# An audio tower on one core: the tokens of a pair stand in 374 columns without a gap, stored packed, and the shared dense part runs over 31 tiles of 384 tokens and one of 64

## The diff under test

An item has 187 columns and a pair 374 without a gap. The second item's 59 tail tokens are its first ones, so the tails of both items are the 118 neighbouring columns 128 to 245, and the second item's main tokens are columns 246 to 373. Queries, the tails' transposes and the weighted sums run over these columns. A mask column multiplied in takes the place of copies to separate halves of the partitions. The stores in DRAM and the output are packed; the store of h is issued as two transfers after the copy of the transposed rows, with a semaphore for each of two buffers. The dense stage runs over tiles of the packed stores. The diff, cut to its core:

```diff
-HALF = 192
+HALF = TOK
 COLS = 2 * HALF
-RT = COLS // 128
+RT = -(-COLS // 128)
+PADDED = RT * 128
 M1 = TOK - 128
+TAILS = 2 * M1
+MAIN2 = 128 + TAILS
...
+DENSE = -(-TOKENS // PADDED)
+LAST = TOKENS - (DENSE - 1) * PADDED
 BASES = 4
-FIRST_ROWS = PAIRS - 6
+FIRST_ROWS = DENSE - 6
...
+def dense_cols(k):
+
+    return LAST if k == DENSE - 1 else PADDED
+
+
+def pairs_of(k):
+
+    return -(-(k * PADDED + dense_cols(k)) // COLS)
...
-        xnT = [sb(f"xnT{i}", [128, COLS]) for i in range(2)]
+        xnT = [sb(f"xnT{i}", [128, 2 * MAIN2]) for i in range(2)]
         QX = HEADS * COLS
-        qx = [wide[:, i * QX:i * QX + QX].rearrange("p (h b n) -> p h b n", h=HEADS // 2, b=2) for i in range(2)]
+        qx = [wide[:, i * QX:i * QX + QX].rearrange("p (i b n) -> p i b n", i=HEADS // 2, b=2) for i in range(2)]
...
-        pT0 = sb("pT0", [128, HEADS, 2, HALF])
-        pT0_flat = pT0[:, :, :, :].rearrange("p h b n -> p (h b n)")
+        pT0_flat = sb("pT0", [128, HEADS * PADDED])[:, :]
+        pT0 = pT0_flat.rearrange("p (h n) -> p h n", h=HEADS)[:, :, 0:COLS].rearrange("p h (b n) -> p h b n", b=2)
         pT1 = sb("pT1", [128, HEADS, HALF])
-        oT = sb("oT", [128, 2, COLS])
+        oT = sb("oT", [128, 2, 2 * MAIN2])
...
+        def tails_of(cols):
+
+            return cols[:, 128:MAIN2]
...
+        def mains_of(cols):
+
+            return cols.rearrange("p (b n) -> p b n", b=2)[:, :, 0:128]
...
-        h2_store = nc.dram_tensor("h2_store", (PAIRS * COLS, D), F32, kind="Internal").ap()
-        xn2T_store = nc.dram_tensor("xn2T_store", (PAIRS * 128, COLS), F32, kind="Internal").ap()
+        h2_store = nc.dram_tensor("h2_store", (TOKENS, D), F32, kind="Internal").ap()
+        xn2T_store = nc.dram_tensor("xn2T_store", (128, TOKENS), F32, kind="Internal").ap()
...
-                sp.wait_ge(s["xn2T_stored"], (k + 1) * 16)
-                sp.dma_start(xs[k % XS], xn2T_store[k * 128:k * 128 + 128, :]).then_inc(xs_in[k % XS], 16)
+                sp.wait_ge(s["xn2T_stored"], pairs_of(k) * 16)
+                n = dense_cols(k)
+                sp.dma_start(xs[k % XS][:, 0:n], xn2T_store[:, k * PADDED:k * PADDED + n]).then_inc(xs_in[k % XS], 16)
+
+            def in_rows(buffer, k):
+
+                return buffer if k < DENSE - 1 else buffer[0:LAST, 0, :]
+
+            def in_store(store, k):
+
+                part = store[k * PADDED:k * PADDED + dense_cols(k), :]
+                return part.rearrange("(t p) x -> p t x", t=RT) if k < DENSE - 1 else part
 
             def load_base(k):
 
                 if k >= BASES:
                     sp.wait_ge(base_stored[k % BASES], k // BASES * 16)
-                sp.wait_ge(s["h2_stored"], (k + 1) * 16)
-                sp.dma_start(base[k % BASES], h2_store[k * COLS:(k + 1) * COLS, :].rearrange("(t p) x -> p t x", t=RT))\
-                  .then_inc(base_in[k % BASES], 16)
+                for i in range(2):
+                    wait(sp, h2_stored[i], (pairs_of(k) + 1 - i) // 2 * 32)
+                sp.dma_start(in_rows(base[k % BASES], k), in_store(h2_store, k)).then_inc(base_in[k % BASES], 16)
 
             def store_base(k):
 
                 sp.wait_ge(s["base_ok"], k + 1)
-                sp.dma_start(out[k * COLS:(k + 1) * COLS, :].rearrange("(t p) x -> p t x", t=RT), base[k % BASES])\
-                  .then_inc(base_stored[k % BASES], 16)
+                sp.dma_start(in_store(out, k), in_rows(base[k % BASES], k)).then_inc(base_stored[k % BASES], 16)
...
-                    wait(sp, s["h2_ok"], d * 2 + 2)
-                    sp.dma_start(h2_store[bass.ds(d * COLS, COLS), :].rearrange("(t p) x -> p t x", t=RT), h2[1 - par])\
-                      .then_inc(s["h2_stored"], 16)
                     wait(sp, s["xn2T_ok"], d + 1)
-                    sp.dma_start(xn2T_store[bass.ds(d * 128, 128), :], xn2T[:, :]).then_inc(s["xn2T_stored"], 16)
+                    sp.dma_start(h2_store[bass.ds(d * COLS, 256), :].rearrange("(t p) x -> p t x", t=2),
+                                 h2[1 - par][:, 0:2, :]).then_inc(h2_stored[1 - par], 16)
+                    sp.dma_start(h2_store[bass.ds(d * COLS + 256, COLS - 256), :], h2[1 - par][0:COLS - 256, 2, :])\
+                      .then_inc(h2_stored[1 - par], 16)
+                    sp.dma_start(xn2T_store[:, bass.ds(d * COLS, COLS)], xn2T[:, 0:COLS]).then_inc(s["xn2T_stored"], 16)
...
-                        act.activation(pT1[:, 2 * two:2 * two + 2, :],
-                                       probs_T_bank(3 * two + 2)[:, 0:COLS].rearrange("p (h n) -> p h n", h=2),
+                        act.activation(pT1[0:TAILS, 2 * two:2 * two + 2, :],
+                                       probs_T_bank(3 * two + 2)[0:TAILS, 0:COLS].rearrange("p (h n) -> p h n", h=2),
                                        ACT.Copy).then_inc(s["pTB_ok"], 1)
...
-                    wait(dve, s["h2_stored"], (pair - 1) * 16)
+                    wait(dve, h2_stored[p], (pair - p) * 16)
...
                 src = pv_ps[:, 0:COLS].rearrange("p (b n) -> p b n", b=2)
-                dst = oT[:, g, :].rearrange("p (t n) -> p t n", t=RT)
-                dve.tensor_copy(dst[:, 0::2, :], src[:, :, 0:128])
-                dve.tensor_copy(dst[:, 1, :].rearrange("p (b n) -> p b n", b=2), src[:, :, 128:HALF])\
+                dve.tensor_copy(mains_of(oT[:, g, :]), src[:, :, 0:128])
+                dve.tensor_copy(tails_of(oT[:, g, :]).rearrange("p (b n) -> p b n", b=2), src[:, :, 128:HALF])\
                    .then_inc(s["oT_ok"], 1)
...
-                    x = dve.tensor_copy(xv_tail[p][64 * half:64 * half + 64, half, :, 0:HD],
-                                        heads[64 * half:64 * half + 64, 1, :, :])
+                    x = dve.tensor_scalar(xv_tail[p][0:TAILS, half, :, 0:HD], heads[0:TAILS, 1, :, :],
+                                          tail_of[0:TAILS, half:half + 1], None, ALU.mult)
...
-                left, main = (128, 0) if j % 2 == 0 else (0, 64)
-                pe.matmul(out[:, :, main:main + 128], q_sb[:, j, :],
-                          xnT[p][:, :].rearrange("p (t n) -> p t n", t=RT)[:, 0::2, :], start=True, stop=True)
-                pe.matmul(out[:, :, left:left + 64], q_sb[:, j, :],
-                          xnT[p][:, 128:256].rearrange("p (b n) -> p b n", b=2), start=True, stop=True)\
+                tail, main = (128, 0) if j % 2 == 0 else (0, M1)
+                pe.matmul(out[:, :, main:main + 128], q_sb[:, j, :], mains_of(xnT[p][:, :]), start=True, stop=True)
+                pe.matmul(out[:, :, tail:tail + M1], q_sb[:, j, :],
+                          tails_of(xnT[p]).rearrange("p (b n) -> p b n", b=2), start=True, stop=True)\
                   .then_inc(s["qx_mm"], 1)
...
+                x = xnT[p]
+                for t, keys in enumerate((x[:, 0:128], tails_of(x), x[:, MAIN2:COLS])):
+                    v = pe.matmul(b_ps[0:TAILS if t == 1 else 128, t * 128:t * 128 + 128], keys, v_sb[:, :],
                                   start=True, stop=True)
...
                     if m == 1:
-                        q = qx[p][:, hp, half, 128:256]
+                        q = tails_of(qx[p][:, hp, half, :])
                     else:
-                        q = qx[p][:, hp, half, 256 * t:256 * t + 128]
+                        q = qx[p][:, hp, half, MAIN2 * t:MAIN2 * t + 128]
                     v = pe.matmul(out[:, t, :], q, xnT[p][:, half * HALF:half * HALF + TOK], start=True, stop=True)
...
                 p = prob[hp % 2]
-                dst = probs_T_bank(3 * hp + turn)[:, 0:COLS].rearrange("p (h n) -> p h n", h=2)
+                dst = probs_T_bank(3 * hp + turn)[0:TAILS if turn == 2 else 128, 0:COLS]\
+                    .rearrange("p (h n) -> p h n", h=2)
                 for h in range(2):
-                    pe.transpose(dst[:, h, 0:128], p[:, h, first:first + 128], ident[:, :])
-                pe.transpose(dst[:, :, 128:HALF], p[:, 2, first:first + 128], ident[:, :]).then_inc(s["pT_tr"], 1)
+                    pe.transpose(dst[:, h, 0:128], keys_of(p[:, h, :]), ident[:, :])
+                pe.transpose(dst[:, :, 128:HALF], keys_of(p[0:TAILS, 2, :]), ident[0:TAILS, 0:TAILS])\
+                  .then_inc(s["pT_tr"], 1)
...
-                        v = pe.matmul(pv_ps[32 * j:32 * j + VW, cols], xv_tail[p][:, half, h, :],
-                                      pT1[:, h, :], start=False, stop=True)
+                        v = pe.matmul(pv_ps[32 * j:32 * j + VW, cols], xv_tail[p][0:TAILS, half, h, :],
+                                      pT1[0:TAILS, h, :], start=False, stop=True)
...
-                    pe.matmul(sh_ps[c][:, 0:COLS], sw1_sb[:, c * 128:c * 128 + 128], xs[k % XS],
+                    pe.matmul(sh_ps[c][:, 0:dense_cols(k)], sw1_sb[:, c * 128:c * 128 + 128], xs[k % XS][:, 0:dense_cols(k)],
                               start=True, stop=True).then_inc(s["sh_mm"], 1)
...
-                for t in range(RT):
```

(85 more changed lines are left out.)

30 lines of the change are left out of this document (15 added, 15 removed).

## The computation

```python
def tok(X, W_in, b_in, W_out, b_out, core_diag):           # 4 recurrent layers
    z_list = [tanh(abs(core_diag[0]) * X * X)]
    for i in range(4):
        X = tanh(X @ W_in[i] + b_in[i])
        z_list.append(tanh((abs(core_diag[i + 1]) * X * X) @ W_out[i] + b_out[i]))
    return mean_of_adjacent_frames(mean(z_list))           # (64, 187, 128)

def attn(x, Q, V):                                         # 8 heads of 16
    w = softmax(einsum('bnd,hde,bme->bhnm', x, Q, x))
    return einsum('bhnd,hdk->bhnk', einsum('bhnm,bmd->bhnd', w, x), V)   # heads joined

def ffn(x, gate_w, w1, w2, w3, sw1, sw2):                  # 8 experts of 512, the top one
    e = argmax(x @ gate_w.T)
    return (silu(x @ w1[e].T) * (x @ w3[e].T)) @ w2[e].T + gelu(x @ sw1.T) @ sw2.T

h = tok(x)
h = h + attn(layernorm(h))
h = h + ffn(layernorm(h))
```

## The kernel as it stood

| | before |
|---|---|
| median of 3 runs | 1587.54 us (1586.79 to 1587.6) |
| the profiled execution, its own time | 1586.84 us |
| its span in the trace | 1585.0 us |
| TensorE matmul busy | 1552.4 us (98%) |
| TensorE weight load busy | 1290.5 us (81%) |
| VectorE / ScalarE / GpSimd busy | 1036.9 / 933.1 / 874.8 us |
| chain of waits that ended last | PE 94%, DVE 2%, POOL 2%, issue 1%, ACT 1% |
| bytes moved | 72.40 MB, mean 46 GB/s |

### Profiler output for the unedited kernel

The page is one execution under the profiler, slowest core; times in us unless marked ns, Lnnn a source line. Parts: engine busy times, 40 slices in busy tenths (PEclk is TensorE's granted clock), DMA queues, the critical chain, the costliest instruction groups (busy, mean ns, idle before and its releaser), DMA issues.

```text
span 1585.0 us, 39726 instructions
## 1 busy us (share of the span) xinstructions
PE 1552.4 (98%) x11485; PEld 1290.5 (81%) x11486; DVE 1036.9 (65%) x2922; ACT 933.1 (59%) x2131; POOL 874.8 (55%) x1095
## 2 busy tenths in 40 slices
PE   6999999999999999999999999999999999999997
PEld 2688777788778788778788778888777889999997
DVE  2467777777777777777777777778421037777775
ACT  4566666666666666666666666665433345555553
POOL 6556666666666666566666566661220016666665
PEclk9999999999999999999999999999999999999999
DMA  3001001000000000100100100101274423333332
GB/s 125 11 20 36 26 26 34 26 26 30 33 25 29 30 25 30 34 25 25 35 25 30 34 25 25 35 17 52 86 219 135 117 67 47 49 47 48 48 47 28
DMA packets 88737, 72.40 MB, mean 46 GB/s; under 512 B 9888, under 2 KB 80096, under 8 KB 88544
## 3 DMA queue, kind: packets, MB, share of 16 engines
q1 hardware_dynamic: 70224, 58.30, 12.5%
q0 software_dynamic: 17872, 13.01, 5.7%
q10 hardware_dynamic: 576, 0.27, 0.1%
HBM read 39.60 MB, written 32.59 MB: 46 GB/s over the span
## 4 chain that ended last, share of the span: by engine, by line
PE 94%; DVE 2%; POOL 2%; issue 1%; ACT 1%; DMA 0%; POOLq 0%; SPq 0%; ACTq 0%; DVEq 0%
PE side_ps L984 21%; PE score_ps L1045 15%; PE side_ps L1014 7%; PE bank L1222 6%; PE score_ps L1222 6%; PE bank L1129 5%; PE bank L1064 5%; PE side_ps L1016 3%; PE bank L1077 3%; PE side_ps L1234 3%; PE bank L1234 3%; PE score_ps L1114 3%; PE side_ps L1114 3%; PE bank L1065 2%; PE bank L1081 2%; PE bank L989 2%
## 5 line engine op out<-in xcount | busy, mean ns | idle before, releaser
L472 POOL TENSOR_TENSOR sq<-xl 128x374 f32<-128x374 f32 x256 | 205.8, 808 | 226.8 <-ACT xl L576 226.0
L1045 PE MATMUL score_ps<-xnT,wide 128*128 128x187 f32 x1512 | 304.5, 324 | 0.0
L826 DVE TENSOR_REDUCE neg_max<-score_ps 128x2 f32<-128x374 f32 x378 | 205.1, 543 | 151.5 <-PE score_ps L1045 144.2
L1045 PEld LDWEIGHTS score_ps<-xnT,wide 128*128 128x128 f32 x1512 | 245.9, 190 | 38.6 <-issue 0.6
L984 PE MATMUL side_ps<-sq,w_out_c 128*128 128x374 f32 x496 | 206.0, 497 | 6.7 <-POOL sq L472 5.8
L744 DVE COPY wide<-side_ps 128x384 f32<-128x384 f32 x256 | 141.9, 554 | 107.0 <-PE side_ps L1016 100.5
L576 ACT ACTIVATE xl<-side_ps,b_in_sb 128x374 f32<-128x374 f32 x248 | 141.9, 572 | 118.6 <-PE side_ps L984 116.9
L512 POOL TENSOR_TENSOR z_sum<-z_sum,z 128x374 f32<-128x374 f32 x192 | 185.3, 977 | 41.6 <-ACT z L576 41.6
L576 ACT ACTIVATE z<-side_ps,b_out_sb 128x374 f32<-128x374 f32 x248 | 142.3, 574 | 99.8 <-PE side_ps L984 99.0
L548 POOL DMA_INDIRECT out_rows<-h_raw,tile_ids x76 | 118.2, 1556 | 79.0 <-DVE h_raw L958 66.0
L611 ACT ACTIVATE wide<-score_ps,neg_max 128x187 f32<-128x187 f32 x378 | 136.0, 413 | 42.6 <-DVE neg_max L826 42.6
(11 more groups left out here) (178 smaller groups left out, 3277.3 us busy)
## 6 DMA issues: line engine op xcount, KB each, us to landing
xin<-in_xT SPq DMA_DIRECT2D x32, 374.0 KB, 3.1
z<-sorted_rows SPq DMA_DIRECT2D x101, 66.0 KB, 1.8
h_store<-rows SPq DMA_DIRECT2D x32, 192.0 KB, 2.1
xn2T_store<-xn2T SPq DMA_DIRECT2D x32, 192.0 KB, 1.9
sq<-xn2T_store SPq DMA_DIRECT2D x32, 192.0 KB, 2.5
wide<-in_w SPq DMA_DIRECT2D x16, 256.0 KB, 3.4
w_sb<-in_w SPq DMA_DIRECT2D x1, 2048.0 KB, 9.2
sorted_rows<-rows,place_i POOLq DMA_INDIRECT x96, 2.3
```

Of the source, the lines that this page charges most:

```text
L472: gp.tensor_tensor(sq[i][:, h, :], xl[i][:, h, :], xl[i][:, h, :], ALU.mult).then_inc(s["squared"], 1)
L826: dve.tensor_reduce(neg_max[:, n % 4, :], scores_in(c, n), AX.X, ALU.max, negate=True)\
L1045: v = pe.matmul(out[:, t, :], q, xnT[p][:, half * HALF:half * HALF + TOK], start=True, stop=True)
```

## Timing with the edit

About level: a run takes 0.34% less time than it did.

The changed kernel takes 1581.9 us (median of 6 runs, 1581.48 to 1583.84), the kernel before, measured beside it, 1587.28 us. The ratio is 0.9966, with a 95% interval of 0.9956 to 0.9976: 5.4 us less, where 13 were forecast.

The account below looks back on a forecast made before the run. TensorE was taken to bound the loop. Savings of 4.3, 3.3 and 2.2 us there and 1.8 and about 1.7 in the dense stage, stated as 13.5 us, less 0.5, gave 1574.5 us, range 1571 to 1581.

Parts of the forecast that it names:

- TensorE sets the pace of the loop: Steady loop: TensorE busy 887.8 of 890 us, VectorE 663, so the loop shortens only by what TensorE no longer streams.
- The price of 0.85 ns a column for each shorter product: TensorE instructions: each costs 0.85 ns per streamed column, taken from start distances of 128-column instructions and transposes.
- the 10 columns taken from each query's tails: Loop: 256 query products each lose 10 columns in two instructions, 17 ns each, 4.3 us in all.
- each tail transpose: Loop: 384 tail transposes each lose 10 columns in one instruction, 8.5 ns each, 3.3 us in all.
- The weighted sums: Loop: 256 groups of four heads go from 192 to 187 columns in two instructions, 8.5 ns each, 2.2 us.
- The dense stage: Last tile, 64 tokens: 16 of 24 down products fall away, 1.8 us; eight up products shrink, about 1.7 us.
- Almost all of that should show in the end: Whole kernel: almost all the time TensorE saves in streaming should appear in the final time.
- The loop's three terms: Loop savings from query products 4.3 us, tail transposes 3.3 us and groups of four heads 2.2 us.
- the 0.5 us taken off for the first and last pairs: First and last pairs: TensorE waits for others there, so 0.5 us is deducted from the summed gain.
- the way to lose: Input load behind three stores on one queue: 0.5 us late for 32 pairs, 16 us, ending at 1590; slower 0.03.

## Afterwards

### Why the prediction was wrong

The forecast was 1574.5 us (1571 to 1581), 13 us less than before; measured were 1581.9, 5.4 us less. The direction was right, the size was not. The main cause is that a float32 instruction with 128 x 128 weights was paid as about 112 ns in this loop also where it streamed 8, 64 or 118 columns, in its own distance or in that of the one behind it, so that taking columns from an instruction of 128 saved next to nothing. That it is the weights that hold the next start is the author's reading of two rows: the gate products' loads start 110 to 112 ns apart while 8 columns stream, and in the changed kernel the values' products with 118 columns of weights start 109 ns ahead of the next, those with 128 columns 112, at 128 streamed columns in both.

**What the time came from.** 3.3 of the 5.4 us are the dense stage's last tile, which has 64 tokens in place of 384: from its first product to the experts' first one 4.85 us pass, against 8.17 before. With that tile run at full width again the changed kernel took 1585.68 us. Another 1.8 us are the loop, from TensorE's first product to the dense stage's first one; 0.8 of them came in 22 steady iterations, at 0.037 us each (34.142 to 34.105 us).

**That TensorE sets the pace of the loop** held: busy 887.8 of 890 us before, 887.6 after. But that figure could not show what TensorE was busy with. Matmul records overlap, so two things disappear in it: that six instructions of 8 columns take 0.59 us, and waits of 0.1 to 0.2 us, such as the one ahead of query 5 (a distance of 200 ns before and 255 after, 109 and 105 without it).

**The price of 0.85 ns a column for each shorter product** was the step that failed, in two terms of the sum. It was taken from instructions of 128 columns. Those start 109 ns ahead of the next (128 columns at 0.85 ns), and the gate products, with 128 x 128 weights and 8 streamed columns, start 112 ns apart: nearly the same, so the rows of 128 columns cannot tell which of the two is paid. Each matmul instruction has a weight load of its own in these traces (11485 and 11486 on the page before). So the 10 columns taken from each query's tails (4.3 us forecast) and from each tail transpose (3.3 us) were hardly worth anything. The first query instruction fell from 109 to 100 ns, and the mixer's instruction behind the pair rose from 317 to 325. The transpose fell from 109 to 105, and the score behind it rose from 161 to 167. The decisive run cut the tails' stream in the kernel before from 128 to 64 columns, which by the column price was worth 27 us: the kernel took 1586.7 us against 1587.5, ratio 0.9995 (0.9986 to 1.0004). Behind five of the eight queries the 53 ns saved were handed back by the very next product; behind the other three most of them went in waits that were there before.

**The weighted sums** (2.2 us forecast) were nearly right: the narrow products of a pair take 2.875 us before and 2.822 after, 1.7 us in 32 pairs. Four heads, with 32 columns of weights each, share a stretch of some 160 ns there, longer than those 112 ns.

**The dense stage** (3.5 us forecast) was right: 3.3 us. Its eight up products of 64 columns took 0.84 us, 105 ns each and not the 54 ns of their columns; for these the prediction did allow for the weights, and for the queries it did not.

**"Almost all of that should show in the end"** failed too, for a smaller part. TensorE's query 5 waits for VectorE's copy of query 4, which stands behind three normalizations of 2.7 us together. The copy does not end earlier by what TensorE saves after step 6 of the loop's 12: it ended 27.234 us into the iteration before and 27.199 after, and 27.242 with the tails cut to 64 columns, where TensorE had come 0.1 us earlier. From the transposes of step 6 to there TensorE gained 0.05 us a pair, and the distance ahead of query 5 grew by 0.055 (0.200 to 0.255). Giving that one copy to ScalarE brought the changed kernel to 1576.5 us and the kernel before to 1582.3. The steady gap between the loops widened from 0.037 to 0.085 us a pair, and the whole loops then differ by 2.6 us, not 1.8, so by the traces the wait had cost the change 0.8 us.

**The sum.** The loop's three terms in the forecast came to 9.8 us, and 1.8 were seen, so 8.0 were missing. 0.8 of them are the wait. The other 7.2 stay missing with the wait out of both kernels: 0.5 in the weighted sums, and 6.7 in the queries and tail transposes, forecast at 7.6 and worth about 0.9. For the queries the 112 ns are shown by the cut to 64 columns. For the tail transposes the reading rests on the two traces alone, since no run cut only them: where the scores or the values' products follow them, their first two weight loads start 112 ns apart, 110 before. Two smaller slips do not change this: the terms as written add up to 13.3 us, not 13.5, and the 0.5 us taken off for the first and last pairs was not borne out, as the loop outside the 22 steady iterations gave 1.0 of its 1.8 us.

**The stores**, cut in two and issued later, cost nothing that shows. The store of the transposed rows took longer to land (2.9 us in place of 1.9), but the loads of new input landed in 3.1 us before and after. That these loads would come 0.5 us late behind the three stores was named as the way to lose, and it did not happen: the transpose ahead of the mixer's instruction on the new input was 109 ns from it before and 105 after.

### What to carry to other kernels

Before pricing a shorter float32 matmul by its columns, look for one in the trace with very few columns: the distance between its starts is the least to price it with. Here it was 112 ns, what about 133 columns cost at 0.84 ns each (an estimate from these 112 ns and the 314 of the mixer's second instruction of 374 columns), and cuts from 128 to 118 or 64 columns gave next to nothing. Whole instructions taken away did give time: 16 down products fewer took the last tile's down products from 2.7 to 1.0 us. Compare the sum over the changed instruction and the one behind it, since the first may shrink and the second hand it back. When two loops are compared by their periods, take the same iterations in both: one shorter iteration too many is as large here as the effect looked for. This woven loop was 99.7% busy (887.8 of 890 us) with waits of 0.1 to 0.2 us in it, hidden by the overlap of the records: price a gain only up to the next point where the busy engine waits for a chain that started earlier, and look at what stands in order ahead of the instruction waited for.

### What the runs showed of the hardware

- An instruction of a float32 product (not of a transpose) with 128 x 128 weights started 112 ns ahead of the next at 8, 64 and 118 columns of stream, but the first ones of a row did not: the first gate instruction stands 29 ns ahead of the second, and in a pair of 64-column instructions the first start-to-start was 56 ns, the second 112, and the 374-column one behind them took 370 in place of 317.
- The hand-back does not come behind every pair: where a transpose or a product with 32 columns of weights followed, 46 to 53 ns stayed saved until the next wait. Why it differs there was not tried.
- Not all products are float32: those that count the tokens of each expert are bfloat16. With 8 columns and 128 x 128 weights they start 25 ns apart in the same loop, less than a quarter of float32's 112. Why they differ was not tried.
- A transpose that streams 118 columns starts 105 ns ahead of the next instruction, whether its weights have 118 columns or 128; one that streams 128 columns, 108 to 109 ns ahead, again with either.
- Fewer columns of weights did give time: the first score behind the gate products starts 242 ns ahead of the second with 128 columns of weights and 233 with 118, at 187 streamed columns in both, and the values' products start 112 and 109 ns ahead of the next, at 128 streamed columns.
- Moving one 0.54 us copy ahead of a 2.7 us block on the same engine cost 39 us, and moving it to another engine gained 5 us, more than the change itself gave the loop (1.8 us).
